# Two key tiles times two halves of the queries in the four column groups, and the products of two steps made together, in an attention kernel on eight cores

## The chip, the cores and the metric

The kernel runs on the 8 NeuronCores of one Trainium2 chip. No core talks to another: each computes its own 512 query rows and writes its own part of the output. A time is the device time in microseconds of the slowest core. The kernel before takes 207.57 us, the median of 3 runs (207.53 to 207.77). In a core, PE (TensorE) multiplies matrices into PSUM, DVE (VectorE) and ACT (ScalarE) read PSUM, POOL (GpSimd) works on SBUF alone, and SP issues transfers. Each engine takes its instructions in the order in which they are written; semaphores are what one waits for another with.

## The reference, cut to what matters

```python
x = x + attn(xn) + ffn(xn)          # xn = layernorm(x), x is 2 x 2048 x 128
# attention, 16 heads of 8 columns
q = split(xn @ q_w.T + q_b) / sqrt(8);  k = split(xn @ k_w.T + k_b);  v = split(xn @ v_w.T + v_b)
scores = einsum('bhqd,bhkd->bhqk', q, k)
ctx = einsum('bhqk,bhkd->bhqd', softmax(scores), v)
out = merge(ctx) @ out_w.T + out_b
# ffn: softmax gate, top 2 of 8 experts, low-rank terms, relu, second matrix
```

What is left out here is the mixture of experts, which the kernel finishes before the part that is changed.

## The kernel before, in words

A core has one batch and a quarter of its queries: TQ = 512 queries against S = 2048 keys, in H = 16 heads. The keys of a head are 16 tiles of 128; two of them make a step, so a head has STEPS = 8 steps, and there are 128 steps, t = 0 to 127. `h` is the head of a step and `s` its place in the head.

Four kinds of work repeat in the loop over t (the steady stretch, about 48 us to 196 us of the span):

- **Maxima** (`max_scores`, L835, two matmuls of 64 rows by 512 columns into a pair of psM's four banks; then `maxima`, L558, one DVE reduction over 1024 columns). They give each query's largest score, which softmax needs, and are made 16 steps ahead: step t makes the maxima of unit t + 16. psM holds two units, so PE's unit m waits until DVE has done unit m - 2 (`m_done`). They end with step 111.
- **Scores** (`scores`, L891): tiles 2t and 2t + 1, each 128 keys by 512 queries, one from the upper and one from the lower 64 rows of kM and qM. A tile needs a bank of PSUM. `ring_order` deals the banks out, always the one used longest ago; there are NEB = 3 banks (psE) up to step TAIL = 114 and 5 from there. So up to step 114 tile n is written where tile n - 3 stood, and PE's matmul of tile n waits until ACT has done the exp of tile n - 3 (`take_bank`). For the second tile of step t that is the first tile of step t - 1.
- **Exp** (L714): one ACT instruction a tile, 512 columns, from the bank into one of 12 buffers `probs`.
- **Products** (`products`, L912): exp'd scores times values, summed in the bank psO. The values of a pair of heads are 30 columns wide, so PE's array is used as four column groups of 32, each with weights, a moving operand and partitions of psO of its own. A call of `products(u, qs)` has 4 matmuls, one a column group: the four key tiles of the two steps 2u and 2u + 1, with the half `qs` of the queries (256 columns). Step t makes one call, for what was scored 3 to 5 steps before (PV_LAG = 3, `due_at`). In the trace a matmul in f32 is two instructions, so a call is 8 of L912.

After two heads psO is full: ACT copies its 512 columns out (`save`, L703) in step s = 3 before the exp, and the first products of the next pair wait for that (`acc_saved`). POOL, for the last but one pair DVE, then adds the four column groups (`sum_groups`, L421 to L430), and transfers put the rows in their places. In step s = 3 PE also turns the next head's maxima into rows (`visit`, L851), ACT copies them (`read_rows`, L679), and POOL sends them to qM (L437). After the last step PE makes the last products, multiplies with the output matrix (`project_pairs` L921, then L953 and L956), and DVE, ACT and POOL put the output together.

PE's order in a step is what the loop writes down: maxima, the two score tiles, products, in s = 3 the visit. Nothing but this order and the semaphores sets when things happen.

Of the kernel before, what the change touches and what calls it, by code (L numbers as in the profile page):

```python
# [74 lines left out]
A_AT = {NSTEP - 3: (0, 1), NSTEP - 2: (1, 2)}  # L75
PV_LAG = 3
NPB = 12
PG = 4
STORES = ((0, 2), (2, H))
LOADS = tuple((h, h + 2) for h in range(0, H, 2))  # L80


def key_tile(s, half):

    return (2 * (s // GT) + half) * GT + s % GT
# [6 lines left out]
    "w_ffn": (("wi", F), ("lora_B", F), ("wo", FC * D), ("bi", FC), ("out_w", D)),  # L92
    "w_end": (("end_w", 2 * D + 2),),
    "w_rows": (("gate_b", E), ("bo", D), ("out_b", D)),
# [9 lines left out]
def due_at(t):  # L104

    return divmod(t - PV_LAG, 2) if t >= PV_LAG else None

# [17 lines left out]
def program(nc, io):  # L125
    with ExitStack() as ctx:
# [19 lines left out]
        wi, lora_b, bi, out_w = (weight(n) for n in ("wi", "lora_B", "bi", "out_w"))  # L146
        end_w = weight("end_w")
        wo = weight("wo").rearrange("p (f d) -> p f d", f=FC)
# [57 lines left out]
        visited, m_rows_ready = sem("visited"), sem("m_rows_ready")  # L206
        moved_done, sums_step, sums_ready = sem("moved_done"), sem("sums_step"), sem("sums_ready")
        heads_placed = [sem(f"heads_placed{i}") for i in range(2)]
# [19 lines left out]
        tiles = [slice(i * GT // 2, (i + 1) * GT // 2) for i in range(2)]  # L228
        queries = [slice(i * TQ // 2, (i + 1) * TQ // 2) for i in range(2)]
        out_bank = [psM[:, 0, i, :].rearrange("p (j d) -> p j d", j=GT) for i in range(2)]  # L230
        even_bank = [psE[:, j % 2, j // 2 * 2 * D:j // 2 * 2 * D + D + 2] for j in range(GT)]
# [18 lines left out]
        def group(t, g):  # L250

            return t[32 * g:32 * g + VROWS, :]

# [3 lines left out]
        def _(sp):  # L257
# [68 lines left out]
            def place_heads(p):  # L326

                sp.wait_ge(sums_ready, p + 1)
# [25 lines left out]
        def _(pool):  # L354
# [60 lines left out]
            def sum_groups(p):  # L415

                src, out = acc[p % 2], sums[p % 2]
                pool.wait_ge(acc_saved, p + 1)
                if p >= 1:
                    pool.wait_ge(sums_ready, p)  # L420
                pool.tensor_copy(group(moved[0], 0), group(src, 1)).then_inc(moved_done, 1)  # L421
                pool.tensor_copy(group(moved[1], 2), group(src, 3)).then_inc(moved_done, 1)
                pool.wait_ge(moved_done, 2 * p + 2)
                pool.tensor_tensor(group(moved[0], 0), group(src, 0), group(moved[0], 0), ALU.add).then_inc(sums_step, 1)  # L424
                pool.tensor_tensor(group(moved[1], 0), group(src, 2), group(moved[1], 2), ALU.add).then_inc(sums_step, 1)  # L425
                pool.wait_ge(sums_step, 2 * p + 2)
# [41 lines left out]
        def _(dve):  # L468
# [104 lines left out]
            dve.wait_ge(acc_saved, last + 1)  # L573
            dve.wait_ge(sums_ready, last)
            dve.tensor_copy(group(moved[0], 0), group(src, 1)).then_inc(moved_done, 1)
            dve.tensor_copy(group(moved[1], 2), group(src, 3)).then_inc(moved_done, 1)
            dve.wait_ge(moved_done, 2 * last + 2)
            dve.tensor_tensor(group(moved[0], 0), group(src, 0), group(moved[0], 0), ALU.add).then_inc(sums_step, 1)
            dve.tensor_tensor(group(moved[1], 0), group(src, 2), group(moved[1], 2), ALU.add).then_inc(sums_step, 1)
            dve.wait_ge(sums_step, 2 * last + 2)  # L580
            dve.wait_ge(dens_placed[last % 2], 16 * (last // 2))
            dve.wait_ge(heads_placed[last % 2], 16 * 2 * (last // 2))
            dve.tensor_tensor(out[:], group(moved[0], 0), group(moved[1], 0), ALU.add).then_inc(sums_ready, 1)

# [26 lines left out]
        def _(act):  # L611
# [86 lines left out]
            def save(p):  # L698

                act.wait_ge(pv_done, (p + 1) * 2 * (KT // PG))  # L700
                if p >= 2:
                    act.wait_ge(sums_ready, p - 1)
                act.copy(acc[p % 2], psO[:]).then_inc(acc_saved, 1)  # L703

            for t in range(NSTEP):
# [3 lines left out]
                for half in range(2):  # L709
                    n = 2 * t + half  # L710
                    act.wait_ge(scores_ready, n + 1)
                    if n >= NPB:
                        act.wait_ge(pv_done, (n - NPB) // PG + 1)
# [5 lines left out]
            act.wait_ge(pv_done, PAIRS * 2 * (KT // PG))  # L719
            act.wait_ge(sums_ready, PAIRS - 2)  # L720
            for i in range(2):
                act.copy(acc[(PAIRS - 1) % 2][:, queries[i]], psO[:, queries[i]]).then_inc(last_saved, 1)
            for j in range(GT):
# [7 lines left out]
        def _(pe):  # L731
# [161 lines left out]

            def products(u, qs):

                h, i = divmod(u, KT // PG)
                pe.wait_ge(exp_done, PG * (u + 1))
                first, last = h % 2 == 0 and i == 0, h % 2 == 1 and i == KT // PG - 1
                if i == 0 and qs.start and h + 1 < H:
                    pe.wait_ge(m_rows_ready, h + 2)  # L900
                if u == 0 and not qs.start:
# [4 lines left out]
                if first and h and not qs.start:  # L906
# [7 lines left out]
                if qs.stop == TQ:  # L914
                    mm.then_inc(pv_done, 1)

# [6 lines left out]
            for t in range(NSTEP):  # L923
# [19 lines left out]
            products(NSTEP // 2 - 1, slice(0, TQ))  # L943
            project_pairs(3, GT)
            warm(psM[:, 1, 1, :], 1)
            pe.wait_ge(loaded["w_end"], 16)
            for j in range(GT):
                if j % 2 == 0:
                    pe.wait_ge(last_saved, j // 2 + 1)
                tokens = acc[(PAIRS - 1) % 2][:, j * P:(j + 1) * P]  # L950
                if j >= 2:
                    pe.wait_ge(even_ready, j - 1)
                pe.matmul(even_bank[j], tokens, end_w[:, 0:D + 2], start=True, stop=True).then_inc(even_projected, 1)  # L953
                if j >= 2:
                    pe.wait_ge(odd_ready, j - 1)
                pe.matmul(odd_bank[j], tokens, end_w[:, D + 2:], start=True, stop=True).then_inc(odd_projected, 1)  # L956

# [46 lines left out]
```

## Time and profile before

| | |
|---|---|
| median of 3 runs | 207.57 us |
| the profiled execution | 207.84 us |
| its span, slowest core (core 2) | 205.9 us (all cores: 204.6 to 205.9) |
| PE, DVE, ACT, POOL busy | 191.7, 177.2, 165.1, 85.3 us |
| granted TensorE clock | 0.995 to 1.000 of full speed on every core |

The span goes from the first to the last instruction of a core; the execution is 1.94 us longer. An instruction's line is that of the kernel's text. A row of the timeline joins instructions of one line that follow each other, with the start of the first, the time to the end of the last, and their number. What stands in brackets is how long the engine was idle before it and what released it.

### The profile page before, as it was taken

To read this page: it belongs to the slowest core of one execution; us is meant where nothing else is said; L and a number is where in the kernel's file an instruction comes from. 1 tells how busy PE (TensorE), PEld (TensorE's weight loads), DVE (VectorE), ACT (ScalarE), POOL (GpSimd) and SP (SyncE) were. 2 spreads that over 40 slices of the span, in tenths; PEclk is the share of its full clock that TensorE was granted. 3 is DMA by queue.
4 is the path that set the end of the run, shared out by engine and by line. 5 is a ranking of instruction groups with operands and counts; after the bars stand their busy time and mean duration, and the time that the engine had idled before them with its cause. 6 is when DMAs were issued, how large, how long until landed. Compare 5 with 4: busy or idle time off the path is not lost.

```text
span 205.9 us, 4831 instructions; the slowest of 8 cores (204.6 to 205.9 us)
## 1 busy us (share of the span) xinstructions
PE 191.7 (93%) x1754; PEld 75.1 (36%) x1755; DVE 177.2 (86%) x239; ACT 165.1 (80%) x328; POOL 85.3 (41%) x172
## 2 busy tenths in 40 slices
PE   6998899999899899989998998999899989989992
PEld 6864632345233223223332332333233323322351
DVE  4768579888899999999999999999999999935822
ACT  3187624326999999999999999999999999999952
POOL 1640392376414175219414821762294148212003
PEclk9999999999999999999999999999999999999998
DMA  5853459960050404314140000000000000000001
GB/s 122 172 176 69 105 155 298 272 143 3 4 115 14 105 4 117 84 48 99 35 115 4 0 17 3 1 13 4 0 4 19 0 1 3 16 0 17 5 0 51
DMA packets 12780, 12.43 MB, mean 60 GB/s; under 512 B 2484, under 2 KB 11796, under 8 KB 12756
## 3 DMA queue, kind: packets, MB, share of 16 engines
q1 hardware_dynamic: 11588, 11.88, 22.3%
q8 instruction: 14, 0.23, 0.5%
q0 software_dynamic: 1024, 0.11, 0.4%
q10 hardware_dynamic: 144, 0.13, 0.2%
q14 instruction: 10, 0.08, 0.1%
HBM read 7.16 MB, written 4.19 MB: 55 GB/s over the span
## 4 chain that ended last, share of the span: by engine, by line
PE 67%; DVE 9%; ACT 8%; issue 7%; DMA 3%; SPq 3%; POOL 2%; POOLq 0%; ACTq 0%; DVEq 0%
PE psO L912 25%; PE psM L835 15%; PE psE L891 11%; DVE pmax L558 7%; ACT probs L714 5%; PE psO L776 3%; PE psE L860 3%; ACT x L703 2%; SPq L289 2%; DMA qM<-m_rows 2%; PE psO L867 2%; PE psE L769 2%; DMA kM<-k_slots 1%; PE psO L860 1%; PE psM L759 1%
## 5 line engine op out<-in xcount | busy, mean ns | idle before, releaser
L558 DVE TENSOR_REDUCE pmax<-psM 128x1 f32<-128x1024 f32 x128 | 148.3, 1218 | 5.8 <-PE psM L835 4.9
L714 ACT ACTIVATE probs<-psE 128x512 f32<-128x512 f32 x244 | 130.8, 599 | 4.8 <-PE psE L891 1.9
L912 PE MATMUL psO<-probs,v_aug 128*30 128x256 f32 (+1 forms) x1016 | 81.2, 392 | 4.8 <-ACT x L703 4.6
L891 PE MATMUL psE<-qM,kM 51*128 51x512 bf16 x244 | 50.7, 379 | 1.2 <-ACT probs L714 1.1
L835 PE MATMUL psM<-kM,qM 48*128 48x512 bf16 x256 | 49.9, 386 | 1.5 <-DMA kM<-k_slots 1.3
L437 POOL DMA_DIRECT2D qM<-m_rows x32 | 18.0, 565 | 44.3 <-ACT m_rows L679 44.1
L912 PEld LDWEIGHTS psO<-probs,v_aug 128*30 128x30 f32 x1016 | 19.9, 106 | 39.8 <-issue 26.1
L835 PEld LDWEIGHTS psM<-kM,qM 48*128 48x128 bf16 x256 | 12.3, 92 | 53.2 <-issue 29.3
L891 PEld LDWEIGHTS psE<-qM,kM 51*128 51x128 bf16 x244 | 21.3, 94 | 15.0 <-ACT probs L714 8.3
L403 POOL CAST m_parts<-rowmax 128x4 bf16<-128x4 f32 x16 | 2.9, 183 | 29.1 <-DVE rowmax L564 26.2
L686 ACT ACTIVATE hs<-psE,w_ffn 128x512 f32<-128x512 f32 x6 | 4.0, 686 | 7.7 <-PE psE L860 4.7
L776 PE MATMUL psO<-ident 128*128 128x128 f32 x36 | 6.7, 373 | 1.6 <-POOL ident L359 1.6
L430 POOL TENSOR_TENSOR sums<-x 30x512 f32<-30x512 f32 x6 | 7.7, 1290 | 0.5
L424 POOL TENSOR_TENSOR x<-x 30x512 f32<-30x512 f32 x6 | 7.6, 1260 | 0.5
L465 POOL TENSOR_TENSOR xn<-xn 128x128 f32<-128x128 f32 x4 | 1.8, 452 | 14.4 <-ACT xn L726 14.4
L425 POOL TENSOR_TENSOR x<-x 30x512 f32<-30x512 f32 x6 | 7.6, 1261 | 0.4
L413 POOL TENSOR_TENSOR hT<-hs 128x512 f32<-128x512 f32 x4 | 5.1, 1270 | 5.8 <-ACT hs L686 5.7
L776 PEld LDWEIGHTS psO<-ident 128*128 128x128 f32 x36 | 6.5, 285 | 1.6 <-POOL ident L359 1.6
L714 ACT ACTIVATE probs<-psM 128x512 f32<-128x512 f32 x12 | 6.8, 635 | 0.0
L860 PE MATMUL psE<-amT,w_ffn 128*128 128x512 f32 x12 | 6.8, 644 | 0.0
L382 POOL TENSOR_TENSOR am<-ga,mask 128x512 f32<-128x512 f32 x2 | 2.1, 1057 | 10.2 <-DVE mask L541 6.9
L679 ACT CAST m_rows<-psO 12x128 bf16<-12x128 f32 x15 | 3.8, 256 | 3.0 <-PE psO L851 2.9
(124 smaller groups left out, 159.0 us busy)
## 6 DMA issues: line engine op xcount, KB each, us to landing
kM<-k_slots SPq DMA_DIRECT2D x32, 96.0 KB, 2.7
qM<-q_slots SPq DMA_DIRECT2D x16, 96.0 KB, 2.7
k_slots<-parts SPq DMA_DIRECT2D x4, 336.0 KB, 3.7
x<-in_x SPq DMA_DIRECT2D x4, 256.0 KB, 5.2
k_slots<-parts SPq DMA_DIRECT2D x4, 224.0 KB, 3.7
w_ffn<-in_w_ffn SPq DMA_DIRECT2D x1, 834.0 KB, 9.6
qM<-m_rows POOLq DMA_DIRECT2D x32, 3.0 KB, 1.7
k_slots<-parts SPq DMA_DIRECT2D x4, 112.0 KB, 4.1
```

The costliest lines, as they stand in the source:

```text
L413: pool.tensor_tensor(hT[:, f, :], hs[f % 2][0][:], hs[f % 2][1][:], ALU.add).then_inc(h_ready, 1)
L424: pool.tensor_tensor(group(moved[0], 0), group(src, 0), group(moved[0], 0), ALU.add).then_inc(sums_step, 1)
L425: pool.tensor_tensor(group(moved[1], 0), group(src, 2), group(moved[1], 2), ALU.add).then_inc(sums_step, 1)
L430: pool.tensor_tensor(out[:], group(moved[0], 0), group(moved[1], 0), ALU.add).then_inc(sums_ready, 1)
L437: pool.dma_start(qM[r:r + NPART, h, :].rearrange("n (t q) -> n t q", q=P), m_rows[h % 2][:]).then_inc(rows_loaded[h % 2], 16)
L558: dve.tensor_reduce(pmax[:, h % 2, qt, c:c + 1], psM[:, m % 2, :, :], AX.XY, ALU.max).then_inc(m_done, 1)
L714: act.activation(probs[:, n % NPB, :], ring(n), ACT.Exp).then_inc(exp_done, 1)
L776: pe.matmul(dst[:, 0:P], ident[:], ident[:], start=True, stop=True)
L835: mm = pe.matmul(psM[:, m % 2, half, :], qM[rows, h, qt * P:(qt + 1) * P], kM[rows, h, c * G:(c + 1) * G], start=True, stop=True)
L860: pe.matmul(z_bank(f), lora_b[:, f * P:(f + 1) * P], amT[s][:], start=False, stop=(s == 1), skip_group_check=True).then_inc(z_ready, 1)
L891: pe.matmul(ring(n), kM[rows, h, s * P:(s + 1) * P], qM[rows, h, :], start=True, stop=True).then_inc(scores_ready, 1)
L912: mm = pe.matmul(psO[32 * g:32 * g + VROWS, qs], v_aug[:, key_tile(s, n % 2), h // 2, w0:w0 + VROWS], probs[:, n % NPB, qs], start=first a ...
```

## The change: what it does

- A column group no longer has a key tile of its own. The four groups hold two key tiles times two shares of the queries (NQ = 2). A share is columns 0 to 127 and 256 to 383, or 128 to 255 and 384 to 511. One call of `products` now serves one step (2 tiles, all 512 queries) with 4 matmuls of 256 columns, as many as before.
- psO is used in 256 columns instead of 512, so ACT's copies at the end of a pair of heads are 256 wide, and `sum_groups` has two copies and two additions of 256 columns where it had two copies and three additions of 512. The last copies are 128 wide, not 256. The end weights are laid out twice, for the two shares.
- The products of steps t - 3 and t - 2 are made in step t, for odd t only; an even step has none. PV_LAG is 2, ACT's copy stands in s = 2, and ACT reads the maxima's rows after both exps of s = 3.
- `ring_order`, the three banks of the scores, and the maxima are as they were.

```diff
-PV_LAG = 3
+PV_LAG = 2
+NQ = 2
+HQ = TQ // NQ
...
 def due_at(t):
-    return divmod(t - PV_LAG, 2) if t >= PV_LAG else None
+    return (t - PV_LAG - 1, t - PV_LAG) if t > PV_LAG and t % 2 else ()
...
+        def share(t, q):
+            return t.rearrange("p (a b c) -> p b a c", a=GT // NQ, b=NQ)[:, q]
+        tiled = lambda t: t.rearrange("p (a c) -> p a c", a=GT // NQ)
...
         def group(t, g):
-            return t[32 * g:32 * g + VROWS, :]
+            return tiled(t[32 * g:32 * g + VROWS, 0:HQ])
...
             def sum_groups(p):
...
-                pool.tensor_copy(group(moved[0], 0), group(src, 1)).then_inc(moved_done, 1)
-                pool.tensor_copy(group(moved[1], 2), group(src, 3)).then_inc(moved_done, 1)
-                pool.wait_ge(moved_done, 2 * p + 2)
-                pool.tensor_tensor(group(moved[0], 0), group(src, 0), group(moved[0], 0), ALU.add).then_inc(sums_step, 1)
-                pool.tensor_tensor(group(moved[1], 0), group(src, 2), group(moved[1], 2), ALU.add).then_inc(sums_step, 1)
...
-                pool.tensor_tensor(out[:], group(moved[0], 0), group(moved[1], 0), ALU.add).then_inc(sums_ready, 1)
+                for q in range(NQ):
+                    pool.tensor_copy(group(moved[q], q), group(src, NQ + q)).then_inc(moved_done, 1)
...
+                for q in range(NQ):
+                    pool.wait_ge(moved_done, NQ * p + q + 1)
+                    pool.tensor_tensor(share(out[:], q), group(src, q), group(moved[q], q), ALU.add).then_inc(sums_ready, 1)
...
             def save(p):
-                act.wait_ge(pv_done, (p + 1) * 2 * (KT // PG))
+                act.wait_ge(pv_done, (p + 1) * 2 * STEPS)
                 if p >= 2:
-                    act.wait_ge(sums_ready, p - 1)
-                act.copy(acc[p % 2], psO[:]).then_inc(acc_saved, 1)
+                    act.wait_ge(sums_ready, NQ * (p - 1))
+                act.copy(acc[p % 2][:, 0:HQ], psO[:, 0:HQ]).then_inc(acc_saved, 1)
...
-                    if half == 0 and s == VISIT and h + 1 < H:
-                        read_rows(h + 1)
+                if s == VISIT and h + 1 < H:
+                    read_rows(h + 1)
...
-            def products(u, qs):
-                h, i = divmod(u, KT // PG)
-                pe.wait_ge(exp_done, PG * (u + 1))
...
+            def products(u):
+                h, s = divmod(u, STEPS)
+                pe.wait_ge(exp_done, 2 * (u + 1))
...
                 for g in range(PG):
-                    n = PG * u + g
-                    s = n // 2 % STEPS
+                    half, q = divmod(g, NQ)
                     w0 = VODD * (h % 2)
-                    mm = pe.matmul(psO[32 * g:32 * g + VROWS, qs], v_aug[:, key_tile(s, n % 2), h // 2, w0:w0 + VROWS],
-                                   probs[:, n % NPB, qs], start=first and not qs.start, stop=last, skip_group_check=True)
+                    mm = pe.matmul(tiled(psO[32 * g:32 * g + VROWS, 0:HQ]), v_aug[:, key_tile(s, half), h // 2, w0:w0 + VROWS],
+                                   share(probs[:, (2 * u + half) % NPB, :], q), start=first, stop=last, skip_group_check=True)
...
-                if due_at(t) is not None:
-                    u, i = due_at(t)
-                    products(u, queries[i])
-                    if s == VISIT and h + 1 < H:
-                        visit(h + 1)
+                for u in due_at(t):
+                    products(u)
+                if s == VISIT and h + 1 < H:
+                    visit(h + 1)
                 if t in A_AT:
                     project_pairs(*A_AT[t])
-            products(NSTEP // 2 - 2, queries[1])
+            products(NSTEP - 2)
             project_pairs(2, 3)
             warm(psM[:, 0, 1, :], 1)
-            products(NSTEP // 2 - 1, slice(0, TQ))
+            products(NSTEP - 1)
             project_pairs(3, GT)
```

On PE, in the middle of the program, four steps of a head stand in a row before like this (psM is the maxima, psE the scores, psO the products; one row of L912 is one call):

```order
L835 MATMUL psM<-kM,qM 128x512 x2
L891 MATMUL psE<-qM,kM 128x512 x2
L912 MATMUL psO<-probs,v_aug 30x256 x4
L835 MATMUL psM<-kM,qM 128x512 x2
L891 MATMUL psE<-qM,kM 128x512 x2
L912 MATMUL psO<-probs,v_aug 30x256 x4
L835 MATMUL psM<-kM,qM 128x512 x2
L891 MATMUL psE<-qM,kM 128x512 x2
L912 MATMUL psO<-probs,v_aug 30x256 x4
L835 MATMUL psM<-kM,qM 128x512 x2
L891 MATMUL psE<-qM,kM 128x512 x2
L912 MATMUL psO<-probs,v_aug 30x256 x4
```

and now, up to the visit that follows step s = 3, like this (in the changed text the maxima are L841, the scores L897, the products L917, the visit L857):

```order
L841 MATMUL psM<-kM,qM 128x512 x2
L897 MATMUL psE<-qM,kM 128x512 x2
L841 MATMUL psM<-kM,qM 128x512 x2
L897 MATMUL psE<-qM,kM 128x512 x2
L917 MATMUL psO<-probs,v_aug 30x256 x8
L841 MATMUL psM<-kM,qM 128x512 x2
L897 MATMUL psE<-qM,kM 128x512 x2
L841 MATMUL psM<-kM,qM 128x512 x2
L897 MATMUL psE<-qM,kM 128x512 x2
L917 MATMUL psO<-probs,v_aug 30x256 x8
L857 MATMUL psO<-ident_bf,m_parts 12x128
```

The products of the even steps have moved behind the scores of the odd step; two pairs of score tiles now follow each other with only a unit of maxima between them, and then come two calls in a row.

On ACT, around the copy at the end of a pair of heads, it is this before (COPY is `save`, CAST is `read_rows`):

```order
L714 ACTIVATE probs<-psE 128x512 x16
L679 CAST m_rows<-psO 12x128
L714 ACTIVATE probs<-psE 128x512 x15
L703 COPY x<-psO 128x512
L714 ACTIVATE probs<-psE 128x512
L679 CAST m_rows<-psO 12x128
```

and now:

```order
L720 ACTIVATE probs<-psE 128x512 x16
L685 CAST m_rows<-psO 12x128
L720 ACTIVATE probs<-psE 128x512 x12
L709 COPY x<-psO 128x256
L720 ACTIVATE probs<-psE 128x512 x4
L685 CAST m_rows<-psO 12x128
```

The copy has moved two exps forward and is half as wide, and the read of the rows has moved one exp back.

## Rows read from the trace of the kernel before

**Rows 1.** The page: busy times; the reductions with busy us, mean ns, idle before
```profile
PE 191.7 (93%) x1754; PEld 75.1 (36%) x1755; DVE 177.2 (86%) x239; ACT 165.1 (80%) x328; POOL 85.3 (41%) x172
...
L558 DVE TENSOR_REDUCE pmax<-psM 128x1 f32<-128x1024 f32 x128 | 148.3, 1218 | 5.8 <-PE psM L835 4.9
```
**Rows 2.** A stretch: length, busy PE, PEld, DVE, ACT, POOL, granted clock, DMA, GB/s
```profile
53.80:180.30 126.50, 122.33 (x1310) 38.99 (x1306) 124.75 (x121) 120.75 (x237) 56.35 (x112) 1.00 0.14 34
```
**Rows 3.** Timeline of a plain step: start, us, engine, line, operation, count
```profile
104.12 0.38 PE L891 MATMUL psE<-qM,kM 51*128 51x512 bf16 x2
104.43 0.64 PE L912 MATMUL psO<-probs,v_aug 128*30 128x256 f32 x8
...
104.53 0.60 ACT L714 ACTIVATE probs<-psE 128x512 f32<-128x512 f32 x1
...
105.00 0.39 PE L835 MATMUL psM<-kM,qM 48*128 48x512 bf16 x2
105.22 0.38 PE L891 MATMUL psE<-qM,kM 51*128 51x512 bf16 x2
```
**Rows 4.** Timeline of DVE: six reductions, then the next six, of the next head
```profile
98.85 6.87 DVE L558 TENSOR_REDUCE pmax<-psM 128x1 f32<-128x1024 f32 x6
105.83 7.10 DVE L558 TENSOR_REDUCE pmax<-psM 128x1 f32<-128x1024 f32 x6
```
**Rows 5.** Timeline of two steps in which the second score tile came late
```profile
51.66 0.61 ACT L714 ACTIVATE probs<-psE 128x512 f32<-128x512 f32 x1
52.33 0.39 PE L891 MATMUL psE<-qM,kM 51*128 51x512 bf16 x1 [0.81 <-ACT probs L714]
...
101.89 0.09 PEld L891 LDWEIGHTS psE<-qM,kM 51*128 51x128 bf16 x1 [0.32 <-ACT probs L714]
102.21 0.15 PEld L912 LDWEIGHTS psO<-probs,v_aug 128*30 128x30 f32 x8 [0.23 <-issue]
```
**Rows 6.** Timeline of PE: two calls of products in a row (step 127)
```profile
196.32 1.07 PE L912 MATMUL psO<-probs,v_aug 128*30 128x256 f32 x16
197.32 0.49 PE L921 MATMUL psM<-w_ffn,rest 128*128 128x128 f32 x2
```
**Rows 7.** Timeline: products, visit, maxima, and ACT's read of the rows
```profile
99.75 0.64 PE L912 MATMUL psO<-probs,v_aug 128*30 128x256 f32 x8
100.36 0.39 PE L835 MATMUL psM<-kM,qM 48*128 48x512 bf16 x2
100.47 0.26 ACT L679 CAST m_rows<-psO 12x128 bf16<-12x128 f32 x1
```
**Rows 8.** Timeline around ACT's copy; below, all who waited for the 7 copies
```profile
108.54 0.38 PE L891 MATMUL psE<-qM,kM 51*128 51x512 bf16 x2
...
109.56 0.64 PE L912 MATMUL psO<-probs,v_aug 128*30 128x256 f32 x8 [0.64 <-ACT x L703]
...
  PE psO L912: 4.6, 7
```
**Rows 9.** Timeline of PE: the score tiles of steps 4, 112 and 114
```profile
53.79 0.38 PE L891 MATMUL psE<-qM,kM 51*128 51x512 bf16 x2
180.26 0.39 PE L891 MATMUL psE<-qM,kM 51*128 51x512 bf16 x1
182.31 0.39 PE L891 MATMUL psM<-qM,kM 51*128 51x512 bf16 x2
```
**Rows 10.** Timeline of the end: exps, the last products, the last projection
```profile
187.24 1.52 ACT L714 ACTIVATE probs<-psE 128x512 f32<-128x512 f32 x3
188.67 1.06 ACT L714 ACTIVATE probs<-psM 128x512 f32<-128x512 f32 x2
...
196.92 0.66 ACT L714 ACTIVATE probs<-psE 128x512 f32<-128x512 f32 x1
197.96 1.06 PE L912 MATMUL psO<-probs,v_aug 128*30 128x512 f32 x8
198.96 0.49 PE L921 MATMUL psM<-w_ffn,rest 128*128 128x128 f32 x2
```

More of the change, by code:

```diff
@@ L92 @@
     "w_ffn": (("wi", F), ("lora_B", F), ("wo", FC * D), ("bi", FC), ("out_w", D)),
-    "w_end": (("end_w", 2 * D + 2),),
+    "w_end": (("end_w", NQ * (2 * D + 2)),),
     "w_rows": (("gate_b", E), ("bo", D), ("out_b", D)),
@@ L146, in program @@
         wi, lora_b, bi, out_w = (weight(n) for n in ("wi", "lora_B", "bi", "out_w"))
-        end_w = weight("end_w")
+        end_w = weight("end_w").rearrange("p (q c) -> p q c", q=NQ)
         wo = weight("wo").rearrange("p (f d) -> p f d", f=FC)
@@ L206, in program @@
         visited, m_rows_ready = sem("visited"), sem("m_rows_ready")
-        moved_done, sums_step, sums_ready = sem("moved_done"), sem("sums_step"), sem("sums_ready")
+        moved_done, sums_ready = sem("moved_done"), sem("sums_ready")
         heads_placed = [sem(f"heads_placed{i}") for i in range(2)]
@@ L326, in place_heads @@
             def place_heads(p):
-                sp.wait_ge(sums_ready, p + 1)
+                sp.wait_ge(sums_ready, NQ * (p + 1))
                 if p == PAIRS - 2:
@@ L419, in sum_groups @@
                 if p >= 1:
-                    pool.wait_ge(sums_ready, p)
-                pool.tensor_copy(group(moved[0], 0), group(src, 1)).then_inc(moved_done, 1)
-                pool.tensor_copy(group(moved[1], 2), group(src, 3)).then_inc(moved_done, 1)
-                pool.wait_ge(moved_done, 2 * p + 2)
-                pool.tensor_tensor(group(moved[0], 0), group(src, 0), group(moved[0], 0), ALU.add).then_inc(sums_step, 1)
-                pool.tensor_tensor(group(moved[1], 0), group(src, 2), group(moved[1], 2), ALU.add).then_inc(sums_step, 1)
-                pool.wait_ge(sums_step, 2 * p + 2)
+                    pool.wait_ge(sums_ready, NQ * p)
+                for q in range(NQ):
+                    pool.tensor_copy(group(moved[q], q), group(src, NQ + q)).then_inc(moved_done, 1)
                 if p >= 2:
@@ L429, in sum_groups @@
                     pool.wait_ge(heads_placed[p % 2], 16 * 2 * (p // 2))
-                pool.tensor_tensor(out[:], group(moved[0], 0), group(moved[1], 0), ALU.add).then_inc(sums_ready, 1)
+                for q in range(NQ):
+                    pool.wait_ge(moved_done, NQ * p + q + 1)
+                    pool.tensor_tensor(share(out[:], q), group(src, q), group(moved[q], q), ALU.add).then_inc(sums_ready, 1)
+                pool.wait_ge(sums_ready, NQ * (p + 1))
             def send_rows(h):
@@ L573, in _ @@
             dve.wait_ge(acc_saved, last + 1)
[L574 to L580, printed above, removed]
+            dve.wait_ge(sums_ready, NQ * last)
+            for q in range(NQ):
+                dve.tensor_copy(group(moved[q], q), group(src, NQ + q)).then_inc(moved_done, 1)
             dve.wait_ge(dens_placed[last % 2], 16 * (last // 2))
             dve.wait_ge(heads_placed[last % 2], 16 * 2 * (last // 2))
-            dve.tensor_tensor(out[:], group(moved[0], 0), group(moved[1], 0), ALU.add).then_inc(sums_ready, 1)
+            for q in range(NQ):
+                dve.wait_ge(moved_done, NQ * last + q + 1)
+                dve.tensor_tensor(share(out[:], q), group(src, q), group(moved[q], q), ALU.add).then_inc(sums_ready, 1)
             for i in range(2):
@@ L712, in _ @@
                     if n >= NPB:
-                        act.wait_ge(pv_done, (n - NPB) // PG + 1)
+                        act.wait_ge(pv_done, (n - NPB) // 2 + 1)
                     act.activation(probs[:, n % NPB, :], ring(n), ACT.Exp).then_inc(exp_done, 1)
-                    if half == 0 and s == VISIT and h + 1 < H:
-                        read_rows(h + 1)
+                if s == VISIT and h + 1 < H:
+                    read_rows(h + 1)
                 if t == Y_STEP:
                     read_y()
[L719 to L722, printed above, removed]
+            act.wait_ge(pv_done, NSTEP)
+            act.wait_ge(sums_ready, NQ * (PAIRS - 2))
+            for i in range(GT // NQ):
+                act.copy(acc[(PAIRS - 1) % 2][:, i * P:(i + 1) * P], psO[:, i * P:(i + 1) * P]).then_inc(last_saved, 1)
             for j in range(GT):
@@ L892, in scores @@
                           start=True, stop=True).then_inc(scores_ready, 1)
-            def products(u, qs):
-                h, i = divmod(u, KT // PG)
-                pe.wait_ge(exp_done, PG * (u + 1))
-                first, last = h % 2 == 0 and i == 0, h % 2 == 1 and i == KT // PG - 1
-                if i == 0 and qs.start and h + 1 < H:
+            def products(u):
+                h, s = divmod(u, STEPS)
+                pe.wait_ge(exp_done, 2 * (u + 1))
+                first, last = h % 2 == 0 and s == 0, h % 2 == 1 and s == STEPS - 1
+                if s == VISIT - PV_LAG + 1 and h + 1 < H:
                     pe.wait_ge(m_rows_ready, h + 2)
-                if u == 0 and not qs.start:
+                if u == 0:
                     pe.wait_ge(v_zeroed, 2)
@@ L905, in products @@
                     pe.matmul(psO[:], zeros_bf[:], ones_bf[:, 0:TQ], start=True, stop=True)
-                if first and h and not qs.start:
+                if first and h:
                     pe.wait_ge(acc_saved, h // 2)
                 for g in range(PG):
-                    n = PG * u + g
-                    s = n // 2 % STEPS
+                    half, q = divmod(g, NQ)
                     w0 = VODD * (h % 2)
-                    mm = pe.matmul(psO[32 * g:32 * g + VROWS, qs], v_aug[:, key_tile(s, n % 2), h // 2, w0:w0 + VROWS],
-                                   probs[:, n % NPB, qs], start=first and not qs.start, stop=last, skip_group_check=True)
-                if qs.stop == TQ:
-                    mm.then_inc(pv_done, 1)
+                    mm = pe.matmul(tiled(psO[32 * g:32 * g + VROWS, 0:HQ]), v_aug[:, key_tile(s, half), h // 2, w0:w0 + VROWS],
+                                   share(probs[:, (2 * u + half) % NPB, :], q), start=first, stop=last, skip_group_check=True)
+                mm.then_inc(pv_done, 1)
             def project_pairs(a, b):
@@ L947, in _ @@
             for j in range(GT):
-                if j % 2 == 0:
-                    pe.wait_ge(last_saved, j // 2 + 1)
-                tokens = acc[(PAIRS - 1) % 2][:, j * P:(j + 1) * P]
+                if j % NQ == 0:
+                    pe.wait_ge(last_saved, j // NQ + 1)
+                tokens = acc[(PAIRS - 1) % 2][:, j // NQ * P:(j // NQ + 1) * P]
                 if j >= 2:
                     pe.wait_ge(even_ready, j - 1)
-                pe.matmul(even_bank[j], tokens, end_w[:, 0:D + 2], start=True, stop=True).then_inc(even_projected, 1)
+                pe.matmul(even_bank[j], tokens, end_w[:, j % NQ, 0:D + 2], start=True, stop=True).then_inc(even_projected, 1)
                 if j >= 2:
                     pe.wait_ge(odd_ready, j - 1)
-                pe.matmul(odd_bank[j], tokens, end_w[:, D + 2:], start=True, stop=True).then_inc(odd_projected, 1)
+                pe.matmul(odd_bank[j], tokens, end_w[:, j % NQ, D + 2:], start=True, stop=True).then_inc(odd_projected, 1)
 def kernel(L0_attn_query, L0_attn_mask, L0_attn_q_w, L0_attn_q_b, L0_attn_k_w, L0_attn_k_b, L0_attn_v_w, L0_attn_v_b,
@@ L978 @@
     }
-    end_w = np.zeros((PG, 32, 2 * D + 2), np.float32)
+    end_w = np.zeros((PG // NQ, NQ, 32, NQ, 2 * D + 2), np.float32)
     for e in range(2):
         r, at = V0 + VW * e, e * (D + 2)
-        end_w[:, r:r + DH, at:at + D] = t(L0_attn_out_w)[D - 2 * DH + e * DH:][:DH]
-        end_w[:, r + DH, D + e] = 1.0
-    weights["end_w"] = end_w.reshape(P, 2 * D + 2)
+        for q in range(NQ):
+            end_w[:, q, r:r + DH, q, at:at + D] = t(L0_attn_out_w)[D - 2 * DH + e * DH:][:DH]
+            end_w[:, q, r + DH, q, D + e] = 1.0
+    weights["end_w"] = end_w.reshape(P, NQ * (2 * D + 2))
     lay = {name: c(np.concatenate([weights[n] for n, _ in parts_of], axis=-1)) for name, parts_of in PACKS.items()}
```

## The prediction

> **What bounds the kernel now.** I read the page first, then one long stretch of the loop, then single steps. PE and DVE are both nearly full [rows 1], and in the 126.5 us from step 4 to step 111 DVE is busy 124.75 us and PE 122.33 [rows 2]. So it has to be read which of them is the later one in a step, and by how little.
>
> DVE: six reductions take 6.87 us and one lasts 1.22 [rows 1, 4], so they follow each other every (6.87 - 1.22) / 5 = 1.13 us; with the small one that joins a head, six take 105.83 - 98.85 = 6.98 us from start to start, 0.2 more than 6 x 1.13 [rows 4]. A head needs 8 x 1.13 + 0.2 = 9.24 us of DVE, 1.155 a step.
>
> PE: from the maxima to the scores 0.22 us, from the scores to the products 0.31, from the products to the next maxima 0.57; together 1.10 us, and the scores do start 1.10 apart [rows 3]. Once in two heads PE stands still for ACT's copy: its products would have started at 108.54 + 0.31 = 108.85 and start at 109.56, 0.7 late; the idle time of all seven is 4.6 us [rows 8]. From step 4 to step 112 the loop takes 180.26 - 53.79 = 126.47 us [rows 9], 1.171 a step, 1.4% over what DVE needs. PE and DVE thus share the bound, and the copy's wait makes the rest.
>
> ACT: where nothing holds it up, three exps start in 188.67 - 187.24 = 1.43 us [rows 10], so 0.48 apart, 0.95 a step. It isn't full, but it stands in a loop. Tile n may be written when the exp of tile n - 3 is done. In a plain step the scores start at 104.12, the first exp 0.41 later at 104.53, it lasts 0.60 to 105.13, and the next step's scores start at 105.22 [rows 3]. Where PE had to wait for an exp it went on 0.06 after the end (51.66 + 0.61 = 52.27, tile at 52.33 [rows 5]). So the second tile of a step can start 0.41 + 0.60 + 0.06 = 1.07 us after the step before, against a period of 1.10: today this loop just doesn't hurt. That 0.03 us is the number on which the change turns.
>
> **The ring of three banks after the change.** The two pairs of tiles now follow each other with one unit of maxima between them, and then both calls of products. Let S be the start of an even step's scores. The odd step's first tile is free at S + 0.22 + 0.22. Its second needs the exp of the even step's first tile, so it starts at S + 1.07, and the products stand behind it in PE's queue, because PE takes them in order. They gain nothing from their own data having been ready for long.
> - scores to exp 0.41, exp 0.60, exp to the late tile 0.06: 1.07 [rows 3, 5]
> - late tile to products: 102.21 - 101.89 = 0.32 [rows 5]
> - two calls in a row: 197.32 - 196.32 = 1.00 [rows 6]
> - maxima to scores: 0.22 [rows 3]
>
> The sum is 2.61 us for two steps, 1.305 a step. ACT is idle when the even step's tile comes (the last exp ends about S - 0.5), so nothing of the 1.07 lies beside other work. Before, two steps took 2.34. In the 54 pairs from step 4 to step 112 the loop costs 54 x 2.61 = 140.9. The visit stands between products and maxima and adds 0.04 (99.75 to 100.36 is 0.61, not 0.57 [rows 7]), 13 times, 0.5. DVE needs 2.31 for two units and has 2.61 for them, so it now waits some 0.3 a pair instead of setting the pace.
>
> The unknown of this sum is the 1.00. The trace shows two calls in a row for the same key tiles and the two halves of the queries; the new ones differ in tiles, read two runs of 128 columns in each operand and add twice into the same part of psO. From above I bound it with two separate calls, 2 x 0.57 = 1.14 [rows 3], from below with twice what the second call adds to one, 2 x (1.00 - 0.57) = 0.86 [rows 3, 6]. I take 1.00, which is the nearest row. Each end moves the whole by 54 x 0.14 = 7.6 us.
>
> **Start of the loop.** Step 3 makes two calls instead of one, 0.43 more. The scores of step 4 start at 53.79 + 0.43 = 54.22; those of step 112 at 54.22 + 140.9 + 0.5 = 195.6, where they were at 180.26 [rows 9]: 15.4 us later. Steps 112 and 113 have no maxima but still three banks: 2.61 - 0.22 = 2.39, so step 114 starts at 198.0, before 182.31: 15.7 later.
>
> **Copy, sums and rows.** ACT's copy now waits for the products of step s = 1, and the next pair's products come only at the end of s = 3, 1.4 us after S. The copy hides in the time in which ACT has no tile; the seven waits of 0.7 us go. In the loop they were part of the 126.47, so their going is already in the 2.61. The read of the rows (0.26 [rows 7]) falls into the same gap, before the exp that starts 0.41 + 0.22 after the maxima. POOL's sums lose three of five pieces' worth of columns; POOL is busy 85.3 of 205.9 us [rows 1] and nothing late waits for it: nothing.
>
> **The end.** From step 114 there are five banks and no maxima, and the ring no longer binds: PE needs about 1.5 us for two steps and ACT 4 x 0.48 = 1.91, so ACT sets the pace. The copy before tile 228 waits for the products that end with step 114's start, near 198.1, and the exp follows about 0.3 later, at 198.4. 27 more starts at 0.48 and one read of the rows (0.3) put the last exp at 198.4 + 13.0 + 0.3 = 211.7, with its end at 212.3 (it lasted 0.66 [rows 10]). The last call but one starts with the exp of step 126, at 211.4; with the projection and the warming matmul that stand behind it (197.96 - 197.32 = 0.64 [rows 6, 10]) the last call starts at 211.4 + 0.57 + 0.64 = 212.6. It has 256 columns a matmul, where the old one had 512 and took 198.96 - 197.96 = 1.00: 0.57. The projection that was at 198.96 is at 213.2, 14.2 us later, and the rest is as it was. The narrower last copies are worth perhaps 0.1.
>
> **Sum.** 205.9 + 14.2 - 0.1 = 220.0 us of span, 221.9 for an execution like the profiled one (1.94 more), which was 0.3 over the median of the runs: 221.6 us.
>
> **Rivals.**
> - *The ring doesn't decide, DVE does (faster).* What speaks for it: two calls in a row save 2 x 0.57 - 1.00 = 0.14 and two pairs of scores in a row 0.31 - 0.22 = 0.09 of PE's time in two steps, so PE alone would need 1.97 where it needed 2.20 [rows 3, 6], and the copy's waits go. Then the loop runs at DVE's 1.155: 108 x 1.155 = 124.7, step 112 at 178.9, 1.4 before now; 0.7 for the copy that falls after step 111 and 0.5 at the end: 205.0 us. Against it: two calls would have to take 0.70 or less, so that 2.61 - 0.30 gets down to DVE's 2.31, and that is below my lower bound; or the exp would have to be 0.3 sooner. This turns at 0.70.
> - *The two calls don't run into each other.* The second has another wait and other tiles, and the operands come in two runs. They cost 1.14: 221.6 + 7.6 = 229.2 us. For it: no row shows this access.
> - *The end gives back what the loop loses (no change).* From step 112 on the sum above gains 15.4 - 14.2 = 1.2 us and 0.1. The loop may lose as much, 54 x 0.02: 2.35 for two steps, so 0.74 for two calls, again below the lower bound. 207.6 us.
>
> The Trainium skill, in TensorEngine Tiling (Array Packing), Key Properties, says that going over from one way of tiling the array to another drains it. Scores use halves of the rows and products use column groups, so half of the changeovers go; by this rule alone the change comes out as the first rival, 205.0 us. The trace agrees with the size of the saving, 0.23 us in two steps; it is PE's time, and in the new order PE waits.
>
> **How the numbers follow.** Ring of three banks, with two calls near 1.00: 0.81. The same with two calls apart, 1.14: 0.08. DVE-bound and faster: 0.08. No change: 0.03. The range is the forecast with both ends of the two calls, 214.0 to 229.2. A difference under 0.2% can't be told from none here; the chances are 0.08 faster, 0.03 the same, 0.89 slower.
>
> **What would show it.** The scores start in pairs, 1.3 us a step; the odd step's second tile starts alone, about 0.6 after the first, with ACT's exp as releaser; ACT has a gap of about 0.6 us once in two steps; DVE has some 0.2 to 0.3 idle a pair; products come as 16 instructions in 1.00 us; nobody waits for the copy; step 112 is near 195.6. The step is wrong if odd steps' tiles start together, or if two calls take under 0.8.

## The result and the profile after

The changed kernel takes 222.58 us, the median of 4 runs (221.91 to 223.69), against 207.55 us (207.50 to 207.77): a ratio of 1.073, 95% interval 1.068 to 1.077. It is slower by 15.0 us. The forecast was 221.6 us, with a range of 214.0 to 229.2. The profiled execution took 222.42 us, with a span of 220.6 on core 5 (all cores: 218.5 to 220.6) and a granted clock of 0.995 to 1.000 on every core, as before. Executions that were slowed by a lower granted clock on some cores are left out of every median, range and ratio of this document.

The time went where the ring of three banks is. This is the timeline of steps 46 and 47 of the changed kernel, the counterpart of [rows 3] (start, us, engine, line, operation, count; L897 are the score tiles, L917 the products, L841 the maxima, L720 the exp):

```profile
109.14 0.38 PE L897 MATMUL psE<-qM,kM 51*128 51x512 bf16 x2
109.55 0.60 ACT L720 ACTIVATE probs<-psE 128x512 f32<-128x512 f32 x1 [0.54 <-PE psE L897]
...
109.58 0.38 PE L897 MATMUL psE<-qM,kM 51*128 51x512 bf16 x1
110.20 0.09 PEld L897 LDWEIGHTS psE<-qM,kM 51*128 51x128 bf16 x1 [0.75 <-ACT probs L720]
110.21 0.39 PE L897 MATMUL psE<-qM,kM 51*128 51x512 bf16 x1 [0.25 <-ACT probs L720]
110.52 1.07 PE L917 MATMUL psO<-probs,v_aug 128*30 128x256 f32 x16
111.52 0.39 PE L841 MATMUL psM<-kM,qM 48*128 48x512 bf16 x2
111.75 0.38 PE L897 MATMUL psE<-qM,kM 51*128 51x512 bf16 x2
```

Read it as a circle. The even step's two tiles start at 109.14. ACT, idle for 0.54 us, starts the first exp 0.41 later and needs 0.60, to 110.15. The odd step's first tile went out at 109.58, but its second needs the bank that this exp has just read, and starts at 110.21, 0.63 after its twin. The products stand behind it: 16 instructions from 110.52, and the next maxima 1.00 later. The next even tiles start at 111.75, 2.61 us after the first ones.

The groups of the page show idle time that wasn't there before (busy us, mean ns | idle us before them, by whom). The first two lines are the kernel before, the other three the changed one:

```profile
L714 ACT ACTIVATE probs<-psE 128x512 f32<-128x512 f32 x244 | 130.8, 599 | 4.8 <-PE psE L891 1.9
L891 PE MATMUL psE<-qM,kM 51*128 51x512 bf16 x244 | 50.7, 379 | 1.2 <-ACT probs L714 1.1
...
L566 DVE TENSOR_REDUCE pmax<-psM 128x1 f32<-128x1024 f32 x128 | 151.2, 1220 | 15.8 <-PE psM L841 15.1
L720 ACT ACTIVATE probs<-psE 128x512 f32<-128x512 f32 x244 | 126.8, 607 | 24.8 <-PE psE L897 24.0
L897 PE MATMUL psE<-qM,kM 51*128 51x512 bf16 x244 | 69.6, 380 | 16.2 <-ACT probs L720 16.2
```

Before, DVE's reductions had 5.8 us of idle time ahead of them [rows 1]; now 15.8. ACT waits for PE's tiles, PE for ACT's exps, and DVE for the maxima that stand in PE's queue; none of the three is full. That is what a loop through two engines looks like on this page, unlike a bound by one. The long stretch, from step 4 to step 112, has the same number of DVE instructions as in [rows 2] (121) and is 14.8 us longer (length, busy PE, PEld, DVE, ACT, POOL, clock, DMA):

```profile
54.10:195.40 141.30, 127.64 (x1309) 44.69 (x1305) 129.12 (x121) 117.34 (x236) 39.78 (x106) 1.00 0.11 30
```

PE has a busy record for 127.64 us of it, but that overstates its work. Its own sum for two steps is 3 x 0.22 + 0.31 + 1.00 = 1.97 us of the 2.61: a matmul is recorded as busy for 0.38 us, though the next can start 0.22 after it. So the late tile's delay of 0.63 - 0.22 = 0.41 us shows as only 0.25 of idle time.

### The profile page after: what moved, and what is told of

It is laid out like the page before. It is cut to its first block, busy times and chain, and to the rows that moved or that the text cites. A ratio compares the mean times of both kernels' runs of the same rounds, so it can differ in the third digit from the quotient of the medians.

```text
span 220.6 us, 4841 instructions; the slowest of 8 cores (218.5 to 220.6 us)
## 1 busy us (share of the span) xinstructions
PE 196.9 (89%) x1763; PEld 82.3 (37%) x1763; DVE 179.6 (81%) x238; ACT 161.6 (73%) x328; POOL 68.7 (31%) x166
## 4 chain that ended last, share of the span: by engine, by line
PE 70%; ACT 19%; issue 3%; DMA 2%; DVE 2%; POOL 1%; SPq 0%; POOLq 0%; ACTq 0%; DVEq 0%
PE psO L917 28%; PE psE L897 18%; ACT probs L720 17%; PE psM L841 10%; DMA x<-in_x 2%; PE psE L866 2%; PE psE L760 2%; PE psO L873 2%; PE psE L775 1%; PE psO L866 1%; PE psM L765 1%; PE psM L925 1%; PE psE L747 1%; PE psM L793 1%; DVE parts L511 1%
## 5 line engine op out<-in xcount | busy, mean ns | idle before, releaser
L566 DVE TENSOR_REDUCE pmax<-psM 128x1 f32<-128x1024 f32 x128 | 151.2, 1220 | 15.8 <-PE psM L841 15.1
L720 ACT ACTIVATE probs<-psE 128x512 f32<-128x512 f32 x244 | 126.8, 607 | 24.8 <-PE psE L897 24.0
L897 PE MATMUL psE<-qM,kM 51*128 51x512 bf16 x244 | 69.6, 380 | 16.2 <-ACT probs L720 16.2
L917 PE MATMUL psO<-probs,v_aug 128*30 128x256 f32 x1024 | 68.4, 385 | 0.3 <-ACT m_rows L685 0.3
L841 PE MATMUL psM<-kM,qM 48*128 48x512 bf16 x256 | 49.3, 382 | 0.0
L897 PEld LDWEIGHTS psE<-qM,kM 51*128 51x128 bf16 x244 | 17.4, 94 | 53.7 <-ACT probs L720 45.0
L917 PEld LDWEIGHTS psO<-probs,v_aug 128*30 128x30 f32 x1024 | 26.4, 107 | 26.3 <-issue 14.0
L841 PEld LDWEIGHTS psM<-kM,qM 48*128 48x128 bf16 x256 | 12.5, 94 | 36.0 <-issue 26.8
L437 POOL TENSOR_TENSOR sums<-x 30x256 f32<-30x256 f32 x12 | 8.6, 713 | 0.9
L720 ACT ACTIVATE probs<-psM 128x512 f32<-128x512 f32 x12 | 6.7, 634 | 0.0
L493 DVE BATCH_NORM_STATS2 stats<-x 128x6 f32<-128x128 f32 x16 | 3.5, 279 | 3.9 <-DMA x<-in_x 3.9
L624 ACT COPY xnT<-psE 128x512 f32<-128x512 f32 x4 | 2.3, 584 | 5.4 <-PE psE L747 5.4
L511 DVE TENSOR_SCALAR parts<-psM,w_qk 128x512 bf16<-128x512 f32 x4 | 3.0, 751 | 3.2 <-PE psM L793 3.2
```

The source lines that it names most:

```text
L437: pool.tensor_tensor(share(out[:], q), group(src, q), group(moved[q], q), ALU.add).then_inc(sums_ready, 1)
L511: dve.tensor_scalar(parts[:, g, 2, :], psKQ[g], qbs[:, 0:1] if g == NG else kb, None, ALU.add).then_inc(lo_ready, 1)
L566: dve.tensor_reduce(pmax[:, h % 2, qt, c:c + 1], psM[:, m % 2, :, :], AX.XY, ALU.max).then_inc(m_done, 1)
L841: mm = pe.matmul(psM[:, m % 2, half, :], qM[rows, h, qt * P:(qt + 1) * P], kM[rows, h, c * G:(c + 1) * G], start=True, stop=True)
L897: pe.matmul(ring(n), kM[rows, h, s * P:(s + 1) * P], qM[rows, h, :], start=True, stop=True).then_inc(scores_ready, 1)
L917: mm = pe.matmul(tiled(psO[32 * g:32 * g + VROWS, 0:HQ]), v_aug[:, key_tile(s, half), h // 2, w0:w0 + VROWS], share(probs[:, (2 * u + half ...
```

## The experiments

The runs share a kernel before of 207.89 us (first four) or 207.92 (the others).

### Pairing alone, in the old layout

```diff
-    return divmod(t - PV_LAG, 2) if t >= PV_LAG else None
+    return (t - PV_LAG) // 2 if t >= PV_LAG and t % 2 else None
...
-                    u, i = due_at(t)
-                    products(u, queries[i])
+                    for i in range(2):
+                        products(due_at(t), queries[i])
...
-                if s == PV_LAG and h and h % 2 == 0:
+                if s == PV_LAG - 1 and h and h % 2 == 0:
                     save(h // 2 - 1)
```

Not shown are the read of the rows after both exps, as in the changed kernel, one wait that moves with the calls, and the last call but one, which now falls into step 127.

> The kernel before with the pairing alone: four key tiles in the column groups as before, but both halves of the queries in every odd step, ACT's copy in s = 2. Theory R (ring of three banks with the products queued behind the late tile): the loop is the changed kernel's, 0.41 + 0.60 + 0.06 + 0.32 + 1.00 + 0.22 = 2.61 us for two steps, scores of step 112 near 195.5; the end is the old one (last call 512 wide, 0.43 more), so 223.0 us. Theory L (the new layout, with its two runs of 128 columns and two sums into one place, costs PE or PSUM something): the old layout keeps two steps at or under 2.34, 207 us or less.

Measured: 222.64 us (222.15 to 223.19), ratio 1.069 (1.064 to 1.074). The timeline of PE in steps 46 and 47:

```profile
110.00 0.38 PE L891 MATMUL psE<-qM,kM 51*128 51x512 bf16 x2
...
110.44 0.38 PE L891 MATMUL psE<-qM,kM 51*128 51x512 bf16 x1
111.06 0.39 PE L891 MATMUL psE<-qM,kM 51*128 51x512 bf16 x1 [0.25 <-ACT probs L714]
111.38 1.07 PE L912 MATMUL psO<-probs,v_aug 128*30 128x256 f32 x16
112.38 0.39 PE L835 MATMUL psM<-kM,qM 48*128 48x512 bf16 x2
112.61 0.38 PE L891 MATMUL psE<-qM,kM 51*128 51x512 bf16 x2
```

The late tile, the 0.32, the 1.00 for two calls and the 2.61 us for two steps are those of the changed kernel, though the column groups hold four key tiles and no operand comes in two runs. The layout has no part in the loss, and theory L has fallen.

### The layout alone

```diff
-PV_LAG = 2
+PV_LAG = 3
...
-    return (t - PV_LAG - 1, t - PV_LAG) if t > PV_LAG and t % 2 else ()
+    return (t - PV_LAG,) if t >= PV_LAG else ()
```

Not shown are the read of the rows between the two exps, where it was before, and the call of the third step from the end, which now stands behind the loop.

> The changed kernel with one call of products in every step (PV_LAG = 3, last copy and read of the rows where they were before): the layout alone. Theory R: two steps take 2.20 to 2.31 again, PE or DVE bound; the wait for ACT's copy falls from 0.7 to about 0.5 each, the end is 0.5 shorter: 206.0 us. Theory L: it stays well over 207.6, toward 222.

Measured: 206.34 us, ratio 0.993 (0.990 to 0.996). It is 16.2 us faster than the changed kernel, with the same products, copies and sums, and faster than the kernel before by 1.5. What waited for ACT's copy (waits: us in total, times, longest), where the kernel before had 4.6 us [rows 8]:

```profile
PE psO L917 <- ACT x L709: 3.1, 7, 0.6
```

The half-wide copy takes 1.5 us off the seven waits. From step 4 (53.72) to step 112 (178.96) the loop takes 125.24 us where it took 126.47, so 1.2 of the 1.5 us lie there; the shorter last call is in the rest, and not the 0.5 that was expected. So the change is the sum of a part that gains about 1.5 us and one that loses about 16.

### The layout, and the copy between the two exps of s = 2

The edit against the run before:

```diff
                     act.activation(probs[:, n % NPB, :], ring(n), ACT.Exp).then_inc(exp_done, 1)
+                    if half == 0 and s == PV_LAG - 1 and h and h % 2 == 0:
+                        save(h // 2 - 1)
...
-                if s == PV_LAG and h and h % 2 == 0:
-                    save(h // 2 - 1)
```

> As the run before, with ACT's copy put between the two exps of s = 2 instead of ahead of s = 3. PE's products of s = 3 no longer find the copy unfinished: the copy starts about 0.6 after the first exp, is over about when PE asks, and the second exp comes 0.3 to 0.4 later without holding up a score tile. The loop then runs at DVE's 1.155 a step: 1.7 us less in the loop, 0.7 for the copy after step 111, 0.5 at the end: 204.6 us. If the waits for the copy are worth nothing because DVE's 128 reductions set the time anyway, it equals the run with the layout alone.

Measured: 205.21 us (205.15 to 205.43), ratio 0.986 (0.981 to 0.990). It is the fastest kernel of this study that computes everything. In the timeline of step 50 the copy (107.17 to 107.54) is over before PE's next products, and PE doesn't name it:

```profile
106.57 0.60 ACT L718 ACTIVATE probs<-psE 128x512 f32<-128x512 f32 x1
107.17 0.37 ACT L709 COPY x<-psO 128x256 f32<-128x256 f32 x1
...
107.28 0.38 PE L897 MATMUL psE<-qM,kM 51*128 51x512 bf16 x2
...
107.68 0.64 PE L917 MATMUL psO<-probs,v_aug 128*30 128x256 f32 x8
```

The stretch from step 4 to step 112:

```profile
53.40:178.00 124.60, 123.30 (x1309) 39.19 (x1305) 123.67 (x121) 119.78 (x236) 39.91 (x106) 1.00 0.13 34
```

It is 124.6 us, and DVE's need was worked out from [rows 4] as 108 x 1.155 = 124.7. With the reductions as they are, nothing is left to gain in the loop. The expectation for the whole was 0.6 us too low. What fell short is the end: from step 112 (178.02) it is 25.3 us to the end of the span, where it was 25.6 before and 1.2 less had been expected.

### The two calls between the tiles of the odd step

```diff
                 scores(2 * t)
+                for u in due_at(t):
+                    products(u)
                 scores(2 * t + 1)
-                for u in due_at(t):
-                    products(u)
```

> The changed kernel with the two calls of an odd step between its first and its second score tile. Theory R: now the first tile of the next odd step waits for the exp of this second tile, 1.07 after it, then 0.32 and 1.00 for the calls: 2.39 us for two steps, with no maxima in that loop; step 112 near 184, 54 x 0.22 = 12 us less than the changed kernel: 210.7 us. If instead two calls in a row cost PE or PSUM time by themselves, nothing moves: 222.6 us.

Measured: 212.28 us, ratio 1.021 (1.016 to 1.026). Timeline of PE, from the calls of step 47 to the late tile of step 49:

```profile
105.07 1.07 PE L917 MATMUL psO<-probs,v_aug 128*30 128x256 f32 x16
106.07 0.39 PE L897 MATMUL psE<-qM,kM 51*128 51x512 bf16 x1
...
106.30 0.59 PE L897 MATMUL psE<-qM,kM 51*128 51x512 bf16 x2
106.79 0.39 PE L841 MATMUL psM<-kM,qM 48*128 48x512 bf16 x2
107.14 0.39 PE L897 MATMUL psE<-qM,kM 51*128 51x512 bf16 x1
...
108.46 0.39 PE L897 MATMUL psE<-qM,kM 51*128 51x512 bf16 x1
```

The late tile of step 47 starts 1.00 after its calls, at 106.07. The tile at 107.14, the first of step 49, comes 1.07 after it, and the next late tile, at 108.46, another 0.32 + 1.00 for the calls: 2.39, as expected. The same PE work in another order is 10 us faster, because the circle no longer has the maxima in it. Step 112 starts at 183.6 (expected 184). The total is 1.6 over the expectation, and all of that lies behind step 112 (26.8 us to the end; the changed kernel 25.2): I had taken the end from the changed kernel. With the tile behind the calls ACT starts its last exp 18.2 us after step 112 (201.83) and not 16.5 (211.89 in the changed kernel), and on the way it is idle for a tile of PE three times from step 114 on, for 0.33, 0.17 and 0.40 us, where the changed kernel has one such wait, of 0.41. That is part of the 1.6 us; the rest isn't accounted for.

### Maxima over half the keys

```diff
-                for half in range(2):
-                    rows = slice(HALF * half, HALF * half + DOTS)
-                    mm = pe.matmul(psM[:, m % 2, half, :], qM[rows, h, qt * P:(qt + 1) * P],
-                                   kM[rows, h, c * G:(c + 1) * G], start=True, stop=True)
+                mm = pe.matmul(psM[:, 0, m % 2, :], qM[0:DOTS, h, qt * P:(qt + 1) * P],
+                               kM[0:DOTS, h, c * G:(c + 1) * G], start=True, stop=True)
```

DVE's reduction is cut to the same 512 columns (not shown).

> The changed kernel with maxima over one of the two row halves only: one matmul of 512 columns a unit into one bank and a DVE reduction over 512 columns, so the maximum is that of half the keys (the part of the computation that is left out); DVE's share of a step falls from 1.13 to about 0.6 us, PE's order stays. Theory R: PE still waits for the exp of the even step's first tile, two steps take 2.61 us, 222.6 us as the changed kernel within 1.5. Rival D (DVE's reductions, or PE and DVE together, set the pace): the loop falls toward ACT's 1.91 us for two steps, 54 x 0.7 = 38 us less, 185 us.

Measured: 222.62 us (222.20 to 223.03), ratio 1.070 (1.065 to 1.074): nothing moved. The page's group of the reductions:

```profile
L566 DVE TENSOR_REDUCE pmax<-psM 128x1 f32<-128x512 f32 x128 | 83.2, 687 | 82.8 <-PE psM L839 82.8
```

and PE's timeline over two steps:

```profile
112.25 0.39 PE L839 MATMUL psM<-kM,qM 48*128 48x512 bf16 x1
112.26 0.60 PE L895 MATMUL psE<-qM,kM 51*128 51x512 bf16 x2
...
113.54 0.39 PE L895 MATMUL psE<-qM,kM 51*128 51x512 bf16 x1 [0.25 <-ACT probs L720]
...
114.86 0.39 PE L839 MATMUL psM<-kM,qM 48*128 48x512 bf16 x1
```

DVE is now idle 82.8 us, and two steps still take 114.86 - 112.25 = 2.61. Rival D has fallen: 68 us of DVE's work less don't buy one.

### The same, with a fourth bank in the ring

```diff
+        if t == STEPS:
+            used.setdefault(NEB, -1)
         if t == TAIL:
```

> As the run before (maxima over half the keys), with the bank that this frees given to the ring of the scores from step 8 on, 4 banks instead of 3; nothing else differs. Theory R: the second tile of an odd step then needs the exp of a tile that was written before the last calls, so it doesn't wait; PE's own work of 1.97 us for two steps or ACT's 1.91 sets the pace: 52 pairs of steps times 2.61 - 1.97 = 0.64, 33 us less than with 3 banks: near 189 us. Rival D: 3 or 4 banks make no difference.

Measured: 195.78 us (195.19 to 197.39), ratio 0.943 (0.938 to 0.948). One bank more takes 26.8 us off the run before, with not one instruction of work removed. The profiled execution (200.39 us) had core 2 at a clock of 0.966; these rows of PE's timeline are core 3's (193.3 us, clock 0.998), steps 16 to 18:

```profile
66.93 0.39 PE L841 MATMUL psM<-kM,qM 48*128 48x512 bf16 x1
66.94 0.39 PE L897 MATMUL psE<-qM,kM 51*128 51x512 bf16 x1
67.16 0.38 PE L897 MATMUL psM<-qM,kM 51*128 51x512 bf16 x1
67.38 0.38 PE L841 MATMUL psM<-kM,qM 48*128 48x512 bf16 x1
67.57 0.40 PE L897 MATMUL psE<-qM,kM 51*128 51x512 bf16 x2
67.90 1.07 PE L917 MATMUL psO<-probs,v_aug 128*30 128x256 f32 x16
68.90 0.39 PE L841 MATMUL psM<-kM,qM 48*128 48x512 bf16 x1
```

The odd step's two tiles start together at 67.57, with no wait that costs anything, and two steps take 68.90 - 66.93 = 1.97 here, PE's own sum. The expectation of 189 us was too low by 7: from step 8 (58.51) to step 112 (168.17) two steps take 2.11 on average, as many of them are 2.1 to 2.3. In those the odd step's second tile is again up to 0.35 behind the first, so the loop with four banks isn't fully open while ACT is nearly full (four exps take 1.91). Over that whole stretch of 109.66 us ACT is busy 107.95 and is seen waiting for a tile only twice, 0.8 us in all. That speaks for ACT as the engine that makes 2.11 out of 1.97, its exps coming a little slower than the 0.48 of the estimate; it isn't shown, since a short wait can hide in the overlap of two records.

### The kernel before, with the copy alone moved

The edit is that of the third run, in the text of the kernel before.

> The kernel before with ACT's copy alone moved between the two exps of s = 2, still 512 wide. The copy takes 0.59 instead of 0.37 and so ends about 109.0 where PE asks at 108.85; 0.3 of the wait of 0.7 should be left, and the loop gets close to DVE's 1.155: 1.2 us less in the loop, 0.4 after step 111: 206.2 us. If the narrow copy of the new layout is what counts, it stays at 207.6.

Measured: 205.73 us (205.31 to 206.22), ratio 0.989 (0.985 to 0.992). Timeline around the copy of the third pair of heads:

```profile
107.77 0.58 ACT L703 COPY x<-psO 128x512 f32<-128x512 f32 x1
...
107.89 0.38 PE L891 MATMUL psE<-qM,kM 51*128 51x512 bf16 x2
...
108.50 0.64 PE L912 MATMUL psO<-probs,v_aug 128*30 128x256 f32 x8 [0.23 <-ACT x L703]
```

PE's products start 0.61 after the tiles instead of 0.31, so 0.3 of the wait is left, as expected; but it costs nothing: psM holds two units for DVE, and DVE's eight reductions from 105.25 to 114.39 follow each other with no gap. The loop from step 4 (54.03) to step 112 (178.61) takes 124.58 us, DVE's pace. With the copy in this place the new layout is worth 205.73 - 205.21 = 0.5 us, not 1.5, and that is no more than the runs of one kernel differ by: most of what it gained was the narrower copy's shorter wait.

## Why the prediction was right, by its steps

- **PE and DVE share the bound, the copy's wait makes the rest.** Held: with PE's wait for the copy down from 4.6 us to 0.3 and 1.9, two quite different kernels (205.21 and 205.73 us) run the loop in 124.6 us, DVE's 124.7.
- **The ring.** Every term came out within 0.01 us in the rows of steps 46 and 47 (0.41, 0.60, 0.06, 0.32, 1.00, 0.22), 2.61 for two steps. From step 4 (54.08; forecast 54.22) to step 112 (195.43; forecast 195.6) it took 141.35 us, where the sum had 141.4. That these terms are the cause, and not only add up, is shown by three edits which leave the work and change the circle: calls between the tiles (2.39), one bank more (1.97 where the ring is open), one call a step (206.34 us). Shortening DVE's reductions, which are not on the circle, changed nothing.
- **1.00 for two calls.** Right: the nearest row held, and neither bound was met. The two runs of 128 columns and the two sums into one place cost nothing: old and new layout show the same 1.00.
- **Copy, sums, rows.** Right: the copy is a 373 ns gap filler, and PE isn't among those who waited for it. The only one is DVE, once, behind its last reduction:

```profile
L709 ACT COPY x<-psO x7: 373/373/373, 72.3 to 198.0; 128x256 f32<-128x256 f32 x7
...
  DVE x L584: 2.6, 1
```

- **The end.** This is the step that missed, by 0.5 us. I let ACT run from tile 228 to the last without a gap, and the last call but one start with its exp. In the timeline ACT has a gap at step 120, the first of the last head, and the last calls wait in PE's own queue:

```profile
204.26 0.11 PEld L897 LDWEIGHTS psE<-qM,kM 51*128 51x128 bf16 x3 [1.44 <-DMA qM<-m_rows]
...
204.68 0.60 ACT L720 ACTIVATE probs<-psE 128x512 f32<-128x512 f32 x1 [0.41 <-PE psE L897]
...
211.08 1.50 PE L917 MATMUL psO<-probs,v_aug 128*30 128x256 f32 x24
211.89 0.75 ACT L720 ACTIVATE probs<-psE 128x512 f32<-128x512 f32 x1
...
213.15 0.64 PE L917 MATMUL psO<-probs,v_aug 128*30 128x256 f32 x8
213.72 0.49 PE L925 MATMUL psM<-w_ffn,rest 128*128 128x128 f32 x2
```

  The rows of the last head's maxima are read on ACT after both exps of step 115, then sent by POOL and a transfer, and they land too late for step 120: at the faster pace of the end (0.95 us a step) four steps are less than that way takes. PE's weight loads stood 1.44 us, ACT 0.41. The prediction doesn't follow this way; in the loop, at 1.3 us a step, it has 5 us. The last exp started at 211.89 (forecast 211.7), the last call at 213.15 (212.6), the last projection at 213.72 (213.2). So the exps explain 0.2 of the 0.5 us. The rest is PE's: the call for step 126 had its exp at 210.94 + 0.73 = 211.67, but it is the third of the three calls that start at 211.08, and its own turn comes at 211.96, 0.3 later. The sum had no term for the calls ahead of it in the queue. From the last projection it was 6.9 us to the end in both kernels. That makes 220.6 us of span against 220.0. The other 0.4 between 222.58 and 221.6 is in how an execution stands to the median, which I had taken over from the kernel before.
- **The rule of the rival.** The Trainium skill says in TensorEngine Tiling (Array Packing), Key Properties, that a change of tiling mode drains the array. The trace agrees: between maxima and tiles, which share a mode, it is 111.75 - 111.52 = 0.23 us, and from a tile to the products 110.52 - 110.21 = 0.31, and the saving of half of these changeovers shows where no wait holds PE up, as in the 1.97 of the run with four banks against the 2.20 that two steps took of PE before. By this rule alone the sign comes out wrong, since in the new order PE waits for ACT and the time saved on it goes into that wait.

## What to carry to other kernels

When PE's instructions are put together to save changeovers, follow each PSUM bank around first: write, start of the reader, reader, release, and then everything that stands in PE's queue behind the instruction that waits for the bank. If the sum is over the period that the busiest engine needs, it is the new period, as it was here (2.61 against DVE's 2.31). Where an engine waits for a short copy, try first to put the copy one instruction earlier in the reader's queue (2.2 us here, one line moved), before anything is regrouped to make it smaller.

## What the runs showed of the hardware that was not expected

- PE's matmuls do not all start in the order of the program. In the run with four banks the program has in an even step maxima (rows 0 to 47), the score tile that goes to psM (rows 0 to 50), then the tile that goes to psE (rows 64 to 114). In its timeline above the psE tile is recorded at 66.94, 0.01 after the maxima on the other row half, and the psM tile, which stands ahead of it, at 67.16. In these rows the halves act as two queues. The products, which need both, stay in order: in all nine traces (one core of each) they start 0.30 us or more after the last tile ahead of them. The same rows show why half-wide maxima save PE nothing: the tile of the same half comes 0.22 later anyway.
- Column groups that share a key tile and read the moving operand in two runs of 128 columns take the same 1.00 us for 16 instructions as groups with four different tiles and one run of 256.
